# A delta-rule recurrence of 512 steps, taken in pairs of steps

## The chip, the cores and the metric

The kernel runs on the 8 cores of one Trainium2 chip. Each core computes one batch element of the output; the recurrence that opens layer 0 runs over all batches and is computed by every core. The metric is device time in microseconds (us) of the slowest core. The engines are TensorE (PE, and PEld for its weight loads), VectorE (DVE), ScalarE (ACT), GpSimd (POOL) and SyncE (SP).

## The reference, cut to what matters

The model has four layers. The change touches the attention half of layer 2, a delta rule with bounds on 16 heads of width 8:

```python
def step(state, qkv):
    q_t, k_t, v_t = qkv
    v_old = jnp.einsum('bhd,bhde->bhe', k_t, state)
    delta = jnp.clip(v_t - v_old, -CLAMP, CLAMP)
    update = jnp.clip(BETA * k_t[..., :, None] * delta[..., None, :], -CLAMP, CLAMP)
    state = state + update
    m = jnp.max(jnp.abs(state), axis=(-2, -1), keepdims=True)
    state = jnp.where(m > STATE_CAP, state * 0.9, state)
    o = jnp.clip(jnp.einsum('bhij,bhj->bhi', state, q_t), -CLAMP, CLAMP)
    return (state, o)
final_state, outs = jax.lax.scan(step, state0, (qT, kT, vT))
```

BETA is 0.9, CLAMP 1, STATE_CAP 10, and q and k have unit length within a head. A core has 512 steps. The other half of layer 2 is a mixture of 8 experts (128 to 512 to 128, GELU), whose result does not depend on the recurrence.

## The kernel before, in words

Every stage is a block of hand-written queues, one per engine, with semaphores between them; within an engine the order is the order of the source, and a barrier ends a stage. Layer 2 is threshold_routing, delta_project, delta_and_experts, delta_with_shrinking (entered only if a state comes near the cap) and delta_output.

**delta_project** (L1439, stage p2) makes k, q and v with 512 tokens in the free dimension and 128 lanes (head times 8) on the partitions. ScalarE moves them out of PSUM, and negates v into the row `r` (L1486). VectorE turns lengths into reciprocals (L1512) and multiplies (L1514), k first and then q. As soon as k is ready, TensorE spreads it with 8 products of 512 columns (L1476) into `keys`: for each of the 8 key components, the value of its head on every lane. ScalarE and VectorE copy 4 of these each (L1494, L1517). GpSimd prepares two small tables (L1457, L1459).

**delta_and_experts** (L1521, stage d2) runs the recurrence on VectorE and the experts on the other engines. Time is cut in 32 chunks of 16 steps. For a chunk GpSimd forms the products of all its keys with the keys of the same and of the next chunk (`outer`, L1659, 16 x 32 = 512 elements per lane), TensorE sums them within a head and multiplies by -BETA (L1680), and ScalarE copies the result into a ring of 6 (`gram`, L1719). In VectorE's queue a step s is:

- L1616 bounds r[t] to delta[t] (one element);
- one filler, an instruction of the work on the chunk before: the product of keys and deltas (`change`, L1576), 8 running sums that give the states (L1581), the largest state (L1583), and, for the chunk after this one, two products and two sums that give the share of the old state (L1595, L1600), added at L1625;
- L1630, a scan over two elements, adds gram times delta to r[t+1], all that the next step needs;
- L1637 adds the same for every later step of this chunk and the next (30 down to 15 elements, the delta as a scalar read by pointer).

L1616 waits for L1630 of the step before and L1630 for L1616 of its own step: a chain of two short instructions. L1637 and the filler stand in the gaps. GpSimd has, besides the outer products, one addition of 512 elements per expert (L1671) once ScalarE has scaled that expert's result (L1742); these are all the instructions that GpSimd has in the stage. TensorE and ScalarE take the outer products of 4 chunks after each expert. After the last step VectorE has the last chunk's states and a maximum over the 32 peaks (L1648).

## Time and profile before

| | us |
|---|---|
| median of 3 runs | 992.51 (992.48 to 994.51) |
| the profiled execution | 1001.6 |
| its span on the slowest core (core 7) | 999.4; the cores range from 983.7 to 999.4 |
| VectorE / TensorE / ScalarE / GpSimd busy on core 7 | 633.8 / 692.6 / 344.0 / 151.7 |
| recurrence: first bound to last bound | 486.7 to 744.7 |

The profile page gives busy time by engine and by group of instructions. The span's middle quarter, slices 20 to 30 of 40, is the recurrence. A group names the line, the engine, the operation, what is written and read, the shapes (partitions x elements), the count, the busy time and the mean of one. Where a group's mean lies above its median, some of its members took much longer.

### The profile page before, as it was taken

How to read it: one execution, taken by the hardware profiler on the slowest of the kernel's cores; microseconds unless marked ns; L12 is line 12 of the kernel's file. 1: busy time of each engine (PE TensorE's matmuls, PEld its weight loads, DVE VectorE, ACT ScalarE, POOL GpSimd, SP SyncE). 2: the span in 40 equal slices, each digit the busy share in tenths (PEclk: the TensorE clock that was granted, in tenths of full speed). 3: DMA queues.
4: the chain of work that ended last, by engine and by line, in shares of the span. 5: the costliest groups of instructions: out<-in, count | busy, mean ns of one | idle time of the engine just before them, and what ended most of it. 6: DMA issues, size and time to landing. Idle time of an engine off the chain costs nothing. (4 is left out here: it accounts for less than half of the span.)

```text
span 999.4 us, 13765 instructions; the slowest of 8 cores (983.7 to 999.4 us)
## 1 busy us (share of the span) xinstructions
PE 692.6 (69%) x3994; PEld 405.0 (41%) x3994; DVE 633.8 (63%) x3110; ACT 344.0 (34%) x795; POOL 151.7 (15%) x231
## 2 busy tenths in 40 slices
PE   1697999993388999824745355547304799995996
PEld 0343366662244566611213123224202456663564
DVE  4643465655624667343799999999994456741543
ACT  2233465553333555322311222022202335663321
POOL 0200044340011333110410221021101300000000
PEclk9998999996588588855865677758657768996899
DMA  4230000001170000023000000000002150000000
GB/s 118 73 66 1 1 1 2 2 2 27 26 168 1 1 2 1 2 86 89 0 1 1 0 1 1 1 1 1 1 0 65 40 160 1 2 2 1 1 1 11
DMA packets 32091, 23.94 MB, mean 24 GB/s; under 512 B 6368, under 2 KB 27776, under 8 KB 32016
## 3 DMA queue, kind: packets, MB, share of 16 engines
q1 hardware_dynamic: 32016, 23.05, 9.2%
q8 instruction: 33, 0.54, 0.2%
q14 instruction: 42, 0.34, 0.1%
HBM read 22.74 MB, written 0.30 MB: 23 GB/s over the span
## 5 line engine op out<-in xcount | busy, mean ns | idle before, releaser
L1637 DVE SCALAR_TENSOR_TENSOR l_steps<-d_gram,l_steps 128x30 f32<-128x30 f32 (+3 forms) x510 | 128.7, 252 | 0.2 <-issue 0.2
L1680 PE MATMUL ps<-d_outer,d_minus_beta 128*128 128x512 f32 (+1 forms) x64 | 54.7, 978 | 105.2 <-ACT d_gram L1719 65.3
L717 POOL TENSOR_SCALAR a_probs<-a_probs,a_rinv 128x512 f32<-128x512 f32 (+3 forms) x128 | 76.6, 612 | 154.2 <-DVE a_rinv L903 154.2
L1630 DVE TENSOR_TENSOR_SCAN l_steps<-d_gram,l_steps 128x2 f32<-128x2 f32 x511 | 85.7, 168 | 1.8
L1719 ACT ACTIVATE d_gram<-ps 128x512 f32<-128x512 f32 (+1 forms) x32 | 18.9, 591 | 177.5 <-DVE l_steps L1637 169.6
L1616 DVE TENSOR_SCALAR l_steps<-l_steps 128x1 f32<-128x1 f32 x512 | 74.4, 145 | 3.0 <-ACT d_gram L1719 2.9
L759 PE MATMUL ps<-a_KT,a_QT 64*128 64x512 f32 (+3 forms) x256 | 72.1, 624 | 2.4 <-ACT a_probs L830 1.0
L1680 PEld LDWEIGHTS ps<-d_outer,d_minus_beta 128*128 128x128 f32 x64 | 15.6, 285 | 139.7 <-issue 88.4
L1581 DVE TENSOR_TENSOR_SCAN l_states<-d_one,l_states,d_change 128x16 f32<-128x16 f32 x248 | 70.5, 284 | 0.3
L770 PE MATMUL ps<-ident,a_probs 128*128 128x128 f32 x416 | 64.9, 298 | 2.2 <-POOL a_probs L717 1.0
L770 PEld LDWEIGHTS ps<-ident,a_probs 128*128 128x128 f32 x416 | 47.6, 148 | 44.0 <-POOL a_probs L717 38.4
L890 DVE TENSOR_REDUCE a_top<-ps 128x1 f32<-128x512 f32 x64 | 41.4, 687 | 36.9 <-PE ps L759 36.9
L783 PE MATMUL ps<-a_PT,a_V 128*64 128x128 f32 x832 | 64.6, 297 | 0.0
L830 ACT ACTIVATE a_probs<-ps,a_top 128x512 f32<-128x512 f32 x64 | 43.4, 683 | 41.1 <-DVE a_top L890 41.1
L2406 ACT ACTIVATE a_PT<-ps 128x512 f32<-128x512 f32 (+1 forms) x96 | 45.4, 528 | 34.7 <-PE ps L2250 22.6
L783 PEld LDWEIGHTS ps<-a_PT,a_V 128*64 128x64 f32 x832 | 47.5, 145 | 12.6 <-issue 12.5
L885 DVE CUSTOM_DVE_ANT_0 a_biased<-ps,bias,a_null_s 128x128 f32<-128x128 f32 (+3 forms) x64 | 32.7, 548 | 27.0 <-PE ps L759 27.0
L830 ACT ACTIVATE a_probs<-a_biased,a_top 128x128 f32<-128x128 f32 (+3 forms) x64 | 35.4, 554 | 41.0 <-DVE a_top L885 40.8
L1659 POOL TENSOR_TENSOR d_outer<-l_key 128x512 f32<-128x512 f32 (+1 forms) x32 | 32.9, 1038 | 60.6 <-PE ps L1680 37.0
L1705 PEld LDWEIGHTS ps<-l_w,d_hT 128*128 128x128 f32 x256 | 38.8, 239 | 8.2 <-issue 5.6
L918 DVE COPY a_PT<-ps 128x512 f32<-128x512 f32 (+3 forms) x64 | 37.1, 580 | 7.7 <-PE ps L770 7.7
L1705 PE MATMUL ps<-l_w,d_hT 128*128 128x128 f32 x256 | 38.1, 320 | 2.2 <-ACT d_hT L1732 2.2
(403 smaller groups left out, 1387.5 us busy)
## 6 DMA issues: line engine op xcount, KB each, us to landing
bias_rows<-table SPq DMA_DIRECT2D x16, 256.0 KB, 9.9
l_w<-in_L_ffn_W_dram SPq DMA_DIRECT2D x16, 256.0 KB, 5.0
g_x<-in_all_latents_dram SPq DMA_DIRECT2D x8, 256.0 KB, 4.7
l_wg<-in_L_ffn_wg_dram SPq DMA_DIRECT2D x8, 192.0 KB, 5.2
l_wu<-in_L_ffn_wu_dram SPq DMA_DIRECT2D x8, 192.0 KB, 5.0
l_wd<-in_L_ffn_wd_dram SPq DMA_DIRECT2D x8, 192.0 KB, 5.2
a_wq<-in_L_attn_Wq_dram SPq DMA_DIRECT2D x2, 512.0 KB, 3.6
a_wo<-in_L_attn_Wo_dram SPq DMA_DIRECT2D x2, 512.0 KB, 7.3
```

Of the source, the lines that this page charges most:

```text
L717: nc.gpsimd.tensor_scalar(probs[:, n % PROBS, 0:width], probs[:, n % PROBS, 0:width], rinv[:, n:n + 1], 1.0, ALU.mult, ALU.mult).then_inc( ...
L759: nc.tensor.matmul(c.ps[n % S_BANKS][:, 0:a.keys(m) * P], queries, keys, start=True, stop=True).then_inc(scored, 1)
L770: last = nc.tensor.transpose(c.ps[T_BANK + side][:, k * P:(k + 1) * P], probs[:, n % PROBS, k * P:(k + 1) * P], c.ident[:])
L783: last = nc.tensor.matmul(c.ps[O_BANK + group % 2][DH * side:DH * (side + 1), (m % GROUP) * P:(m % GROUP + 1) * P], a.values(w, m, side, k ...
L830: nc.scalar.activation(probs[:, n % PROBS, 0:width], src, ACT.Exp, bias=top[:, n:n + 1], scale=-1.0 if a.bias is not None else 1.0, accum_ ...
L1581: pieces.append(lambda d=d, start=start: nc.vector.tensor_tensor_scan(k.states[:, j, d, :], one[:], change[:, d, :], start, ALU.mult, ALU. ...
L1616: chain.mark(nc.vector.tensor_scalar(share, k.r[:, t:t + 1], -CLAMP, CLAMP, ALU.max, ALU.min))
L1630: chain.mark(nc.vector.tensor_tensor_scan(pair(S + t + 1, S), row[:, s:s + 2], pair(t, 2 * S + 1), 0.0, ALU.mult, ALU.add))
L1637: last = nc.vector.scalar_tensor_tensor(out=k.r[:, rest], in0=row[:, s + 2:n], scalar=share, in1=k.r[:, rest], op0=ALU.mult, op1=ALU.add)
L1680: nc.tensor.matmul(c.ps[gram_banks[j % 2]][:, 0:CHUNK * width(j)], minus_beta[:], outer[:, j % 2, :, 0:width(j)], start=True, stop=True).t ...
L1705: last = nc.tensor.matmul(c.ps[4 + d % 2][:, q * P:(q + 1) * P], hT[:, d % 2, f, q * P:(q + 1) * P], k.w2[:, d, f, :], start=f == 0, stop= ...
L2406: nc.scalar.activation(PT[:, late % 2, hl, part_at[part]:part_at[part] + widths[part]], c.ps[exp_banks[n % 3]][:, 0:widths[part]], ACT.Exp ...
```

## The change

Two steps are taken as one couple. `keys` and a new `key3` hold three columns per couple, [-k0, c k0, k1], where c is BETA times the product of the couple's two keys in a head, and a new table `terms` holds, for each of 256 couples, three groups of 7 terms, with a table `bounds` beside it. One scan over the 21 elements of a couple (state = min(term - state, bound)) sums the terms and yields both bounded deltas. Its terms are written by three instructions: a small product of 6 elements that gives the share of the couple just finished (on the chain), and two scalar_tensor_tensor of 42 down to 21 elements, one per delta, that add the shares of the couple before that to all later couples ("one pair late"). Their reads of the sums and their writes are 7 words apart.

Of the work on the chunk before, GpSimd takes `change` and the product for the base (now from sums of the changes, `weights_of`), plus a small copy; VectorE keeps the 8 running sums, one sum over `change` (136 elements) and one for the base (216 elements, inner step 24 words). The peaks per chunk go; one maximum over all 4096 states stands at the end. The outer products come in halves of a chunk (8 x 48 and 8 x 36 elements, a ring of 8), and the experts' addition in pieces of 128 elements, one per chunk. delta_project builds the tables.

```diff
-WINDOW = 2 * CHUNK
-RING = 6
-PIECES = 2
-PER_EXPERT = CHUNKS // E
+PAIR = CHUNK // 2
+HALF = PAIR // 2
+COUPLES = S // 2
+RING = 8
+LAST_A, LAST_B, SUM_A, SUM_B, BASE, CUT = 1, 2, 3, 4, 5, 6
+SLOTS = 7
+OPEN = 1e30
+ROOT_BETA = 0.9 ** 0.5
...
-        self.steps = sb("steps", [P, 3, S])
-        self.delta = self.steps[:, 0, :]
-        self.r = self.steps[:, 2, :]
+        self.terms = sb("terms", [P, COUPLES, 3, SLOTS])
+        self.bounds = sb("bounds", [P, COUPLES, 3, SLOTS])
+        self.key3 = sb("key3", [P, COUPLES, 3])
+        self.start3 = sb("start3", [P, COUPLES, 3])
+        self.minus_beta = sb("minus_beta", [P, P])
...
+                pool.wait_ge(filled, 1)
+                nc.gpsimd.tensor_scalar(k.spread[:], k.spread[:], ROOT_BETA, None, ALU.mult).then_inc(scaled_up, 1)
+                nc.gpsimd.memset(bounds[:], OPEN).then_inc(cleared, 1)
+                nc.gpsimd.memset(terms[:], 0.0).then_inc(cleared, 1)
+                pool.wait_ge(cleared, 2)
+                nc.gpsimd.memset(bounds[:, :, 0, BASE:], CLAMP).then_inc(opened, 1)
+                nc.gpsimd.memset(bounds[:, :, 2, BASE:], CLAMP).then_inc(opened, 1)
+                nc.gpsimd.memset(bounds[:, :, 1, 0:1], 0.0).then_inc(opened, 1)
+                nc.gpsimd.memset(terms[:, :, 1, 0:1], OPEN).then_inc(opened, 1)
...
-                for d in range(DN):
-                    nc.tensor.matmul(c.ps[d][:], k.spread[:, d, :], k.key[:], start=True,
-                                     stop=True).then_inc(spread_made, 1)
+                for n, (d, part) in enumerate(halves):
+                    if n >= 8:
+                        pe.wait_ge(dve_spread if n % 2 else act_spread, n // 2 - 3)
+                    nc.tensor.matmul(c.ps[n % 8][:, 0:3 * rows3], k.spread[:, d, :],
+                                     key3[:, part * rows3:(part + 1) * rows3, :].rearrange("p n c -> p (n c)"),
+                                     start=True, stop=True).then_inc(spread_made, 1)
...
+                dve.wait_ge(linked, 1)
+                chain.mark(nc.vector.tensor_scalar(link[:, 0, :], c.ps[5][:, 0:COUPLES], -1.0, None, ALU.mult))
+                chain.link(nc.vector.tensor_copy(link[:, 1, :], c.ps[5][:, 0:COUPLES]))
+                for t, src in ((key3, k.key), (start3, k.v)):
+                    first, second = couples(src[:])[:, :, 0:1], couples(src[:])[:, :, 1:2]
+                    chain.mark(nc.vector.tensor_scalar(t[:, :, 0:1], first, -1.0, None, ALU.mult))
+                    chain.mark(nc.vector.tensor_copy(t[:, :, 2:3], second))
+                    chain.wait()
+                    nc.vector.tensor_tensor(t[:, :, 1:2], link[:, 0, :].unsqueeze(2), first, ALU.mult).then_inc(mixed, 1)
+                dve.wait_ge(mixed, 3)
+                dve.wait_ge(opened, 4)
+                chain.mark(nc.vector.tensor_tensor(bounds[:, :, 1, BASE:], link[:, 0, :].unsqueeze(2).broadcast_to([P, COUPLES, 2]),
+                                                   link[:, 1, :].unsqueeze(2).broadcast_to([P, COUPLES, 2]), ALU.max))
+                chain.mark(nc.vector.tensor_copy(terms[:, :, :, BASE:BASE + 1].rearrange("p n g o -> p n (g o)"), start3[:]))
...
+                def later(p, at):
+
+                    j, i = divmod(p, PAIR)
+                    u, row = 2 * j + i // HALF, 2 * (i % HALF) + (at == SUM_B)
+                    lo, last = columns(u)
+                    n = last - (i + 2)
+                    if n <= 0:
+                        return None
+                    coefs = gram[:, u % RING, row, 3 * (i + 2 - lo):3 * (last - lo)].rearrange("p (n c) -> p n c", c=3)
+                    sums = terms[:, p + 2:p + 2 + n, :, at:at + 1].rearrange("p n g o -> p n (g o)")
+                    own = terms[:, p, 2 if at == SUM_B else 0, CUT:CUT + 1]
+                    return nc.vector.scalar_tensor_tensor(out=sums, in0=coefs, scalar=own, in1=sums, op0=ALU.mult,
+                                                          op1=ALU.add)
...
+                def weights_of(j):
+
+                    return nc.vector.tensor_reduce(change[:, (j + 1) % 4, :, CHUNK:CHUNK + 1],
+                                                   change[:, j % 4], AX, ALU.add)
 
                 def base_of(j):
 
-                    pieces = []
-                    per = DN // PIECES
-                    for i in range(PIECES):
-                        part = slice(i * per, (i + 1) * per)
-                        end = k.states[:, j, part, CHUNK - 1:CHUNK]
-                        pieces.append(lambda part=part, end=end: nc.vector.tensor_tensor(
-                            given[:, part], k.keys[:, part, (j + 2) * CHUNK:(j + 3) * CHUNK],
-                            end.broadcast_to([P, per, CHUNK]), ALU.mult))
-                    for i in range(PIECES):
-                        part = slice(i * rows, (i + 1) * rows)
-                        pieces.append(lambda part=part: nc.vector.tensor_reduce(
-                            base[:, part], given[:, :, part].rearrange("p d t -> p t d"), AX, ALU.add))
-                    return pieces
-
-                nc.vector.tensor_scalar(minus_beta[:], k.same_head[:], -BETA, None, ALU.mult).then_inc(marked, 1)
-                chain.link(nc.vector.memset(one[:], 1.0))
+                    return nc.vector.tensor_reduce(
+                        terms[:, (j + 2) * PAIR:(j + 3) * PAIR, :, BASE:BASE + 1].rearrange("p n g o -> p n (g o)"),
+                        given[:].rearrange("p d n c -> p n c d"), AX, ALU.add)
...
+                    for i in range(PAIR):
+                        p = j * PAIR + i
+                        if i % HALF == 0:
+                            dve.wait_ge(gram_copied, min(2 * j + i // HALF + 1, halves))
+                        line = terms[:, p].rearrange("p g s -> p (g s)")
+                        last = nc.vector.tensor_tensor_scan(line, line, bounds[:, p].rearrange("p g s -> p (g s)"), 0.0,
+                                                            ALU.subtract, ALU.min)
+                        if i == PAIR - 1:
+                            last.then_inc(scanned, 1)
+                        else:
+                            chain.mark(last)
+                        cut_at = chain.n
+                        if p > 0:
+                            first = later(p - 1, SUM_A)
+                            if first is not None:
+                                chain.mark(first)
+                            second = later(p - 1, SUM_B)
+                            if second is not None:
+                                if (p - 1) % HALF == HALF - 1:
+                                    second.then_inc(half_done, 1)
+                                else:
+                                    chain.mark(second)
+                        if i == PAIR - 1:
+                            dve.wait_ge(scanned, j + 1)
+                        else:
+                            dve.wait_ge(dve_done, cut_at)
+                        if p + 1 < COUPLES:
+                            u, row = 2 * j + i // HALF, 2 * (i % HALF)
+                            at = 3 * (i + 1 - columns(u)[0])
+                            chain.mark(nc.vector.tensor_tensor(
+                                terms[:, p + 1, :, LAST_A:LAST_B + 1].rearrange("p g s -> p s g"),
+                                gram[:, u % RING, row:row + 2, at:at + 3],
+                                cut(p, 1).rearrange("p o s -> p (o s)").unsqueeze(2).broadcast_to([P, 2, 3]), ALU.mult))
+                        next_ready = chain.n
+                        if j > 0:
+                            if i == 1:
+                                dve.wait_ge(changed, j)
+                                weights_of(j - 1).then_inc(stated, 1)
+                            if i == 4 and j < CHUNKS - 1:
+                                dve.wait_ge(gave, 2 * j)
+                                base_of(j - 1).then_inc(based, 1)
+                            for d in states_at.get(i, ()):
+                                chain.mark(states_of(j - 1, d))
+                        if p + 1 < COUPLES:
+                            dve.wait_ge(dve_done, next_ready)
+                            if p > 0 and (p - 1) % HALF == HALF - 1:
+                                dve.wait_ge(half_done, (p - 1) // HALF + 1)
+                            if i == PAIR - 1 and 1 <= j < CHUNKS - 1:
+                                dve.wait_ge(based, j)
...
+                nc.vector.tensor_reduce(top[:], k.states[:].rearrange("p j d t -> p (j d t)"), AX, ALU.max,
+                                        apply_absolute_value=True).then_inc(over_found, 1)
...
+                for j in range(CHUNKS + QB):
+                    for u in (2 * j + RING, 2 * j + RING + 1):
+                        if u < halves:
+                            outers(u)
+                    if j < CHUNKS:
+                        pool.wait_ge(scanned, j + 1)
+                        nc.gpsimd.tensor_tensor(
+                            change[:, j % 4, :, 0:CHUNK].rearrange("p d (n two) -> p d n two", two=2),
+                            outer_columns(j),
+                            cut(j * PAIR, PAIR).unsqueeze(1).broadcast_to([P, DN, PAIR, 2]),
+                            ALU.mult).then_inc(changed, 1)
+                    if j < CHUNKS - 2:
+                        if j >= 1:
+                            pool.wait_ge(based, j)
+                        after = slice((j + 2) * PAIR, (j + 3) * PAIR)
+                        nc.gpsimd.tensor_copy(given[:, DN], k.start3[:, after]).then_inc(gave, 1)
+                        pool.wait_ge(stated, j + 1)
+                        nc.gpsimd.tensor_tensor(
+                            given[:, 0:DN], k.keys[:, :, after, :],
+                            change[:, (j + 1) % 4, :, CHUNK:CHUNK + 1].unsqueeze(3).broadcast_to([P, DN, PAIR, 3]),
+                            ALU.mult).then_inc(gave, 1)
```

## Rows read from the trace of the kernel before

**Rows 1.** Page, parts 1 and 2: busy time by engine; VectorE's busy tenths in 40 slices.

```profile
PE 692.6 (69%) x3994; PEld 405.0 (41%) x3994; DVE 633.8 (63%) x3110; ACT 344.0 (34%) x795; POOL 151.7 (15%) x231
...
DVE  4643465655624667343799999999994456741543
```

**Rows 2.** Busy time of each engine (instructions) in the recurrence stretch, core 7.

```profile
486.70:744.90 258.20, 117.99 (x382) 65.30 (x380) 254.96 (x1993) 46.53 (x96) 40.10 (x38) 0.69 0.00 1
```

**Rows 3.** Groups by line and shape, VectorE, 486 to 749 us (busy us, mean ns).

```profile
L1600 DVE TENSOR_REDUCE d_base<-d_given 128x8 f32<-128x64 f32 x60 | 14.8, 247 | 0.0
L1595 DVE TENSOR_TENSOR d_given<-l_keys,l_states 128x64 f32<-128x64 f32 x60 | 12.8, 212 | 0.0
...
L1576 DVE TENSOR_TENSOR d_change<-l_keys,l_steps 128x128 f32<-128x128 f32 x32 | 9.0, 282 | 0.1
L1583 DVE TENSOR_REDUCE d_peak<-l_states 128x1 f32<-128x128 f32 x32 | 8.7, 273 | 0.0
...
L1637 DVE SCALAR_TENSOR_TENSOR l_steps<-d_gram,l_steps 128x30 f32<-128x30 f32 x31 | 7.5, 243 | 0.2 <-issue 0.2
...
L1637 DVE SCALAR_TENSOR_TENSOR l_steps<-d_gram,l_steps 128x15 f32<-128x15 f32 x31 | 7.1, 228 | 0.0
...
L1648 DVE TENSOR_REDUCE d_top<-d_peak 128x1 f32<-128x32 f32 x1 | 0.2, 186 | 0.0
```

**Rows 4.** Single lines on VectorE: duration ns min/median/max, first and last start.

```profile
L1581 DVE TENSOR_TENSOR_SCAN l_states<-d_one,l_states,d_change x248: 230/241/1268, 507.6 to 747.2; 128x16 f32<-128x16 f32 x124
L1581 DVE TENSOR_TENSOR_SCAN l_states<-d_one,d_change x8: 175/183/1045, 499.9 to 503.6; 128x16 f32<-128x16 f32 x8
...
L1630 DVE TENSOR_TENSOR_SCAN l_steps<-d_gram,l_steps x511: 129/148/1041, 486.9 to 744.5; 128x2 f32<-128x2 f32 x171
...
L1616 DVE TENSOR_SCALAR l_steps<-l_steps x512: 134/146/156, 486.7 to 744.7; 128x1 f32<-128x1 f32 x171
```

**Rows 5.** VectorE in order of time, one step with no filler (start us, us).

```profile
708.54 0.14 DVE L1616 TENSOR_SCALAR l_steps<-l_steps 128x1 f32<-128x1 f32 x1
708.72 0.16 DVE L1630 TENSOR_TENSOR_SCAN l_steps<-d_gram,l_steps 128x2 f32<-128x2 f32 x1
708.80 0.23 DVE L1637 SCALAR_TENSOR_TENSOR l_steps<-d_gram,l_steps 128x15 f32<-128x15 f32 x1
708.95 0.15 DVE L1616 TENSOR_SCALAR l_steps<-l_steps 128x1 f32<-128x1 f32 x1
```

**Rows 6.** All engines in order of time, where GpSimd meets VectorE, twice.

```profile
501.87 1.04 POOL L1659 TENSOR_TENSOR d_outer<-l_key 128x512 f32<-128x512 f32 x1 [3.55 <-PE ps L1680]
501.91 1.04 DVE L1581 TENSOR_TENSOR_SCAN l_states<-d_one,d_change 128x16 f32<-128x16 f32 x1
...
710.59 1.31 DVE L1637 SCALAR_TENSOR_TENSOR l_steps<-d_gram,l_steps 128x27 f32<-128x27 f32 x1
710.59 1.26 POOL L1671 TENSOR_TENSOR g<-g,d_weighted 128x512 f32<-128x512 f32 x1 [4.41 <-ACT d_weighted L1742]
```

**Rows 7.** Groups by line and shape, GpSimd, whole span (busy us, mean ns).

```profile
L1659 POOL TENSOR_TENSOR d_outer<-l_key 128x512 f32<-128x512 f32 x31 | 32.3, 1052 | 60.6 <-PE ps L1680 37.0 <-SPq L1568 23.6
L1671 POOL TENSOR_TENSOR g<-g,d_weighted 128x512 f32<-128x512 f32 x8 | 10.1, 1262 | 149.3 <-ACT d_weighted L1742 149.3
...
L1459 POOL MEMSET l_gather<- 128x1024 f32 x1 | 1.0, 951 | 0.0
L1659 POOL TENSOR_TENSOR d_outer<-l_key 128x256 f32<-128x256 f32 x1 | 0.6, 608 | 0.0
```

**Rows 8.** All engines in order of time, the projection stage before the recurrence.

```profile
471.04 0.69 DVE L1514 TENSOR_TENSOR l_key<-p_raw_k,p_length 128x512 f32<-128x512 f32 x1
...
471.84 9.43 PE L1476 MATMUL ps<-l_key,l_spread 128*128 128x512 f32 x16 [4.20 <-DVE l_key L1514]
...
475.49 0.69 DVE L1514 TENSOR_TENSOR l_q<-p_raw_q,p_length 128x512 f32<-128x512 f32 x1
...
481.30 0.69 DVE L1517 COPY l_keys<-ps 128x512 f32<-128x512 f32 x1 [1.03 <-PE ps L1476]
```

320 lines of the change are left out of this document (153 added, 167 removed).

## Prediction

> **What bounds the kernel now.** I read the busy time first, then the recurrence alone. By the page no engine fills the span [rows 1], but VectorE's digits stand at 9 or more from the 21st slice to the 30th, and in the recurrence stretch, 258.2 us of 999.4, VectorE is busy 254.96 us, while GpSimd has 40.1 us in 38 instructions [rows 2]. So VectorE's queue sets the length of this stage; TensorE and ScalarE follow it.
>
> Next the queue itself. In a step without a filler the bound (L1616) starts at 708.54, the scan (L1630) at 708.72, the long update (L1637) at 708.80, the next bound at 708.95: 0.41 us a step [rows 5]. Two readings of these four rows carry the sum. An instruction that waits for nothing starts 0.08 us before the one in front of it ends (scan 0.16 long, next start after 0.08; update 0.23 long, next after 0.15), so its place in the queue is its duration less 0.08. One that waits for a result starts 0.04 after its end (0.14 long, next start after 0.18).
>
> Last, the outliers. L1616 has 512 instances, all within 134 to 156 ns; L1630 has a median of 148 and a maximum of 1041, the running sums (L1581) medians of 183 and 241 and maxima of 1045 and 1268 [rows 4]. The timeline shows why: the running sum at 501.91 lasts 1.04 us beside a GpSimd product that runs from 501.87 for 1.04, and the update at 710.59 lasts 1.31 us beside a GpSimd addition of 1.26 [rows 6]. The VectorE instruction loses 1.04 - 0.18 = 0.86 and 1.31 - 0.24 = 1.07, on average some 0.25 less than GpSimd's duration (0.18 and 0.19 in these two, more where the product begins under an instruction that is not held). L1616 reads one tensor and is never held; what is held reads two. So a GpSimd instruction in this stage is not beside the chain, it is in it. With 30 products at 1.04 - 0.25 = 0.79 and 8 additions at 1.01 the stalls are 31.8 us, and the chain alone is (258.2 - 31.8) / 32 = 7.08 us a chunk, 0.44 a step.
>
> **VectorE's own queue after the change.** Per couple of steps: a scan of 21, two updates with a pointer scalar, one product of 6.
>
> - Scan. From 2 elements (148) to 16 (183) [rows 4] are 2.5 ns an element; 21 give 0.196 us, a place of 0.12.
> - Updates. From 15 to 30 elements 228 to 243 ns [rows 3]: 1.0 ns each on 213. The new ones have 42 down to 21, mean 31.5, but read and write 7 words apart. The nearest row on steps is L1600, 64 elements at 16 words: 247 ns, where reductions of 32 and 128 adjacent elements take 186 and 273, which puts 64 at 215 [rows 3]; 0.5 ns an element for one stepped stream. Two stepped streams: between 1.0 (nothing) and 2.0 (both in full); I take 1.75. Duration 0.268, place 0.19, twice 0.38 (bounds 0.33 and 0.39).
> - Product. Two-input products take 212 ns for 64 and 282 for 128 [rows 3], so 0.15 for 6; the next scan waits for it: 0.15 + 0.05 = 0.20. The scan's own result is covered by the two updates.
>
> Bare couple 0.12 + 0.38 + 0.20 = 0.70 (0.64 to 0.73), against 0.82 for two bare steps. The wait after the product hides 0.13 us of filler. Beyond that, per chunk: the sum over 136 elements 0.20 - 0.13 = 0.07; three places with two running sums (241 ns [rows 4], a place of 0.16 each) 3 x 0.19 = 0.57; two places with one, 2 x 0.03 = 0.06; the sum of 216 for the base at 1.4 ns (L1600's rate, 247 less a fixed 157) 0.46 long, 0.38 - 0.13 = 0.25. Together 0.95. A chunk is 8 x 0.70 + 0.95 = 6.55 us (6.02 to 7.04): 32 x (6.55 - 7.08) = **-17 us** (-34 to -1). Fewer instructions, but the two pointer updates cost more than the bounds that go.
>
> On that reduction the Trainium skill (Vector Engine (DVE) Microarchitecture Reference, "5.2 Measured stream behaviour on trn2") speaks against the change: it gives 2.5 ns a column where a stream steps 24 words every element, which is the inner step of the base. By it that sum would last 0.70 us and the stage be 32 x 0.24 = 7.7 us longer, 1019 in place of 1011; L1600's 1.4 ns is at 16 words, and no row has 24.
>
> **GpSimd's instructions, in the chain by the reading above.** Its rates: outer products 1052 ns for 512 and 608 for 256, 1.73 ns an element on 0.165; additions 1262 for 512, so 2.14 on the same fixed part [rows 7]. Per chunk after: outer products of 384 (0.83) and 288 (0.66), less 0.25 each: 0.58 + 0.41; the product `change`, 128 elements, 0.42: 0.17; the product for the base, 192 elements, 0.50 to 0.58: 0.30; the addition, 128 elements, 0.45: 0.20; the copy of 24 is shorter than 0.25: 0. Sum 1.66 us, against 31.8 / 32 = 0.99 before: **+21.5 us**. Bounds: 0.72 a chunk (-9) if each half costs 0.36, as the product of 256 would (0.61 less 0.25), and the others nothing; 2.1 (+36) if the short ones are let off only half of the 0.25. Why more, when two products leave VectorE? On VectorE they cost a place of 0.20 and twice 0.13, mostly hidden behind the chain's wait; on GpSimd they stop the chain for longer than that, and the outer products grow from 512 to 672 elements a chunk, since each couple carries three columns, and pay a fixed part twice.
>
> A second rule to weigh: the Trainium skill (GPSIMD Engine Reference, "Performance pitfalls for Q7 kernels") has reads with a step over 8 bytes at half as much again per element. `change` reads the deltas 14 and 21 words apart; with it that product lasts about 0.53, stalls 0.28, and the sum is 3.5 us larger. No row of this trace has such a read on GpSimd.
>
> Queue order on GpSimd: behind `change` stand the copy, the base product (after VectorE's second couple), the addition, two outer products, some 2.9 us of work in a chunk of 8.2, so VectorE's waits for `changed` (second couple) and `gave` (fifth) find them done. The gram ring of 8 halves is 4 chunks ahead. I count nothing for these waits.
>
> **The projection stage.** Now TensorE begins to spread the key at 471.84, 0.1 us after k is ready (471.04 + 0.69); 8 products of 512 columns take 9.43; the last copy starts at 481.30 and lasts 0.69 [rows 8]. After, it needs `key3`, which stands behind q in VectorE's queue: q is ready at 475.49 + 0.69 = 476.2; between come a product of 256 (0.42 by the rate above, 0.5 with steps), two link rows (0.85) and three instructions for key3 (1.45): 479.0, or 7.1 later. Then 16 products of 384 columns, 6144 instead of 4096: 9.43 x 1.5 = 14.1 if the added columns run at the mean rate of the old ones, 11.8 if at twice that rate, as the mean holds TensorE's lower clock level too; I take 13. End 479.0 + 13 + 0.5 = 492.5 against 482.0: **+10.5 us** (8 to 13). GpSimd's two fills of 5376 elements at 951 / 1024 ns [rows 7] are 5 us each and end before VectorE asks for them.
>
> **The end.** `change` of the last chunk is on GpSimd, 0.2 more than now; a maximum over 4096 elements at 0.91 ns is 3.9, against 0.27 and 0.19 (L1583, L1648) [rows 3]: **+3.7 us**.
>
> **Sum.** -17 + 21.5 + 10.5 + 3.7 = +18.7. The profiled execution took 1001.6 for a span of 999.4; its VectorE stretch is the same length whatever the clock of TensorE, so the difference carries over to the median: 992.5 + 18.7 = **1011 us**.
>
> **Rivals.**
>
> - A, the other side: halves and short instructions of GpSimd stall VectorE far less than long ones, because most of a short one is the 0.25 that holds nobody. Place: `change`, base, addition, outer halves. Price 0.72 us a chunk: -17 - 9 + 14.2 = -11.8, 981 us. It decides below 1.02 us of stall a chunk. For it: GpSimd's fixed part weighs more in short ones. Against: 0.25 is already taken off each. 0.15.
> - B, steps of 7 words cost nothing: chunk 6.02, -34 + 21.5 + 14.2 = +2, 994.5 us. For it: L1630 reads and writes pairs 512 and 1024 words apart and still takes 148. 0.10.
> - C, stepped streams cost in full (7.04 a chunk) and short stalls keep half of the 0.25 (2.1): -1 + 36 + 14.2 = +49, 1041 us at its far end. For it: no row has an update with two stepped streams, and none a GpSimd instruction under 256 elements in this stage. 0.13.
> - D, a wait turns up: VectorE reaches `changed` or `gave` before GpSimd, which itself waits until VectorE lets go of what they share; 0.3 us a chunk, +10, 1021. 0.10.
> - E, the change doesn't do what it says: the table's scan lets a state near the cap through and the step-by-step branch runs, with many barriers for each of 512 steps, milliseconds. 0.01.
> - The forecast, 1000 to 1023: 0.51.
>
> A measurement of this kernel can tell about 0.2% (2 us) from no change. Faster by more: A and the lower edge of B, 0.17. Within: most of B and the edge of A, 0.07. Slower: 0.76. The range reaches from A's upper half to most of C, 985 to 1036, and leaves out about 0.08 on the left and 0.08 on the right.
>
> **What the profile after would show.** Right: VectorE's scan of 21 at about 0.20; updates 0.25 to 0.28; clean chunks of 6.5 us; some instructions of 0.4 to 0.8 us beside each GpSimd one; recurrence about 263 us; projection 10 longer; a reduction of about 4 us at the end. Wrong: GpSimd instructions with no long VectorE instruction beside them (A), updates at 0.245 (B), VectorE idle ahead of the sums (D).

## The result, and the profile after

The changed kernel takes 1013.9 us (median of 4 runs, 1012.09 to 1016.56) where the kernel before takes 993.07 in the same comparison: a ratio of 1.021, 95% interval 1.0184 to 1.0236, 20.8 us slower. The forecast was 1011. In some executions of any kernel here the cores of one die show a lower granted clock and the time is some per cent longer; the ratios leave these executions out.

Measured on the cores, the loss has three places. The stretches are: projection, from that stage's first VectorE instruction to the first bound or scan of the recurrence; recurrence, to the last one; end, to the instruction that decides on the step-by-step branch. Each is the median of eight cores; for the recurrence these lie within 0.6 us of each other. For the projection they lie within 2.6 before; after, seven lie from 41.0 to 42.7 and one is at 36.9, for a reason that experiment 4 gives.

| | projection | recurrence | end | sum |
|---|---|---|---|---|
| before | 27.8 | 257.6 | 4.2 | 289.6 |
| after | 42.5 | 260.4 | 8.6 | 311.5 |
| difference | +14.7 | +2.8 | +4.4 | +21.9 |
| predicted | +10.5 | +4.5 | +3.7 | +18.7 |

The page, parts 1 and 2 (busy time, and the busy tenths of VectorE and GpSimd in 40 slices):

```profile
PE 718.2 (71%) x4076; PEld 430.9 (43%) x4076; DVE 655.1 (65%) x2459; ACT 354.9 (35%) x830; POOL 224.2 (22%) x386
...
DVE  4643466656424677427799999999994556741543
...
POOL 0200044330011334123433333333321300000000
```

VectorE has 2459 instructions for 3110 [rows 1], and is busy longer. GpSimd has gone from 151.7 to 224.2 us. The busy times in the recurrence, in the columns of [rows 2]:

```profile
490.50:751.00 260.50, 150.20 (x445) 93.34 (x444) 258.85 (x1327) 56.30 (x127) 96.36 (x180) 0.75 0.00 1
```

GpSimd is busy 96.36 us in 180 instructions, where it was 40.10 in 38, and VectorE is at 258.85 of 260.5. A queue with a third fewer instructions fills the same time. The groups by line and shape on VectorE, from 487 to 757 us (busy us, mean ns), answer to [rows 3]:

```profile
L1641 DVE TENSOR_TENSOR_SCAN l_states<-d_one,l_states,d_change 128x16 f32<-128x16 f32 x248 | 79.1, 349 | 0.1
L1688 DVE TENSOR_TENSOR l_terms<-d_gram,l_terms 128x6 f32<-128x6 f32 x255 | 61.2, 240 | 0.0
L1664 DVE TENSOR_TENSOR_SCAN l_terms<-l_terms,l_bounds 128x21 f32<-128x21 f32 x256 | 47.6, 186 | 4.1 <-ACT d_gram L1809 2.7
...
L1651 DVE TENSOR_REDUCE l_terms<-d_given 128x24 f32<-128x216 f32 x30 | 18.7, 623 | 0.0
L1636 DVE SCALAR_TENSOR_TENSOR l_terms<-d_gram,l_terms 128x42 f32<-128x42 f32 x62 | 14.8, 281 | 0.2 <-issue 0.2
...
L1636 DVE SCALAR_TENSOR_TENSOR l_terms<-d_gram,l_terms 128x21 f32<-128x21 f32 x62 | 12.2, 237 | 0.0
...
L1714 DVE TENSOR_REDUCE d_top<-l_states 128x1 f32<-128x4096 f32 x1 | 4.4, 4420 | 0.0
```

The scan of 21 elements (L1664) is short, 186 ns with its stalls. The two L1688 and L1641 are not what their sizes ask for: 240 ns for six elements, 349 for a running sum that had a clean median of 241 [rows 4]. The base's sum (L1651) lasts 623 ns, which no stall explains, since its 30 instances lie between 615 and 628. The same view for GpSimd, answering to [rows 7] (the small copy, L1750, is left out):

```profile
L1727 POOL TENSOR_TENSOR d_outer<-l_key 128x384 f32<-128x384 f32 x31 | 25.7, 828 | 26.1 <-SPq L1620 23.4 <-PE ps L1770 2.6
L1741 POOL TENSOR_TENSOR d_change<-l_keys,l_terms 128x128 f32<-128x128 f32 x32 | 20.6, 645 | 116.4 <-DVE l_terms L1664 116.4
L1727 POOL TENSOR_TENSOR d_outer<-l_key 128x288 f32<-128x288 f32 x31 | 20.6, 664 | 0.1
L1752 POOL TENSOR_TENSOR d_given<-l_keys,d_change 128x192 f32<-128x192 f32 x30 | 17.8, 593 | 46.0 <-DVE d_change L1646 46.0
L1759 POOL TENSOR_TENSOR g<-g,d_weighted 128x128 f32<-128x128 f32 x32 | 14.2, 449 | 0.0
```

And VectorE and GpSimd in order of time in the middle of the stage (start us, us; the pattern of [rows 6] again), first where they meet, then two couples of which GpSimd has nothing:

```profile
642.04 0.19 DVE L1664 TENSOR_TENSOR_SCAN l_terms<-l_terms,l_bounds 128x21 f32<-128x21 f32 x1
...
642.15 0.74 DVE L1636 SCALAR_TENSOR_TENSOR l_terms<-d_gram,l_terms 128x39 f32<-128x39 f32 x2
642.21 0.59 POOL L1752 TENSOR_TENSOR d_given<-l_keys,d_change 128x192 f32<-128x192 f32 x1 [1.52 <-DVE d_change L1646]
642.76 0.45 POOL L1759 TENSOR_TENSOR g<-g,d_weighted 128x128 f32<-128x128 f32 x1
642.80 0.43 DVE L1688 TENSOR_TENSOR l_terms<-d_gram,l_terms 128x6 f32<-128x6 f32 x1
643.15 1.51 DVE L1641 TENSOR_TENSOR_SCAN l_states<-d_one,l_states,d_change 128x16 f32<-128x16 f32 x2
643.17 1.45 POOL L1727 TENSOR_TENSOR d_outer<-l_key 128x384 f32<-128x384 f32 x2
...
644.59 0.17 DVE L1664 TENSOR_TENSOR_SCAN l_terms<-l_terms,l_bounds 128x21 f32<-128x21 f32 x1
644.68 0.45 DVE L1636 SCALAR_TENSOR_TENSOR l_terms<-d_gram,l_terms 128x36 f32<-128x36 f32 x2
...
645.05 0.15 DVE L1688 TENSOR_TENSOR l_terms<-d_gram,l_terms 128x6 f32<-128x6 f32 x1
645.13 0.23 DVE L1641 TENSOR_TENSOR_SCAN l_states<-d_one,l_states,d_change 128x16 f32<-128x16 f32 x1
645.29 0.17 DVE L1664 TENSOR_TENSOR_SCAN l_terms<-l_terms,l_bounds 128x21 f32<-128x21 f32 x1
```

Two updates that last 0.45 us when alone last 0.74 beside the base product; the product of 6 elements 0.43 instead of 0.15 beside the addition; two running sums 1.51 instead of 0.38 beside two outer products. With `change` at 639.88, which makes the product at 640.05 last 0.51 instead of 0.16, a chunk loses 0.28 + 0.27 + 1.13 + 0.35 = 2.03 us. Two clean scans, 644.59 and 645.29, are 0.70 apart with one filler between them. Eight such distances, one for each place in a chunk, sum to 6.34 us; two of the places always meet a GpSimd instruction here, and theirs are the distances with the stall taken off. With the stalls, 6.34 + 2.03 = 8.37 is the chunk that repeats in the trace (8.38).

The projection stage and the first instructions behind it, in order of time, beside [rows 8]:

```profile
452.60 4.58 POOL L1476 MEMSET l_bounds<- 128x5376 f32 x1
...
456.38 5.60 DVE L1542 TENSOR_SCALAR p_length<-p_length 128x512 f32<-128x512 f32 x1 [5.06 <-ACT p_length L1519]
457.12 4.58 POOL L1477 MEMSET l_terms<- 128x5376 f32 x1
...
465.40 0.69 DVE L1545 TENSOR_TENSOR l_key<-p_raw_k,p_length 128x512 f32<-128x512 f32 x1
...
470.31 0.69 DVE L1545 TENSOR_TENSOR l_q<-p_raw_q,p_length 128x512 f32<-128x512 f32 x1
...
472.27 0.50 DVE L1558 TENSOR_TENSOR l_key<-p_link,l_key 128x256 f32<-128x256 f32 x1
...
472.87 13.46 PE L1504 MATMUL ps<-l_key,l_spread 128*128 128x384 f32 x32 [5.05 <-issue]
...
486.36 0.56 DVE L1567 COPY l_keys<-ps 128x384 f32<-128x384 f32 x1 [0.73 <-PE ps L1504]
```

TensorE begins to spread the key at 472.87, 25.0 us after the stage's first VectorE instruction (447.89); before, it was 14.5. The line to look at is the second: the maximum over 512 lengths lasts 5.60 us. It lies beside GpSimd's two table fills.

### The profile page after: what moved, and what is told of

It is laid out like the page before. It is cut to its first block and busy times, and to the rows that moved or that the text cites. A ratio compares the mean times of both kernels' runs of the same rounds, so it can differ in the third digit from the quotient of the medians.

```text
span 1011.6 us, 13652 instructions; the slowest of 8 cores (1000.5 to 1011.6 us)
## 1 busy us (share of the span) xinstructions
PE 718.2 (71%) x4076; PEld 430.9 (43%) x4076; DVE 655.1 (65%) x2459; ACT 354.9 (35%) x830; POOL 224.2 (22%) x386
## 5 line engine op out<-in xcount | busy, mean ns | idle before, releaser
L1770 PE MATMUL ps<-d_outer,l_minus_beta 128*128 128x384 f32 (+2 forms) x128 | 68.4, 678 | 95.0 <-POOL d_outer L1727 94.5
L1636 DVE SCALAR_TENSOR_TENSOR l_terms<-d_gram,l_terms 128x42 f32<-128x42 f32 (+3 forms) x508 | 120.3, 278 | 0.2 <-issue 0.2
L1809 ACT ACTIVATE d_gram<-ps 128x384 f32<-128x384 f32 (+1 forms) x64 | 28.5, 445 | 186.1 <-DVE l_terms L1636 178.5
L1770 PEld LDWEIGHTS ps<-d_outer,l_minus_beta 128*128 128x128 f32 x128 | 30.4, 268 | 121.9 <-POOL d_outer L1727 116.1
L1641 DVE TENSOR_TENSOR_SCAN l_states<-d_one,l_states,d_change 128x16 f32<-128x16 f32 x248 | 79.1, 349 | 0.1
L890 DVE TENSOR_REDUCE a_top<-ps 128x1 f32<-128x512 f32 x64 | 41.4, 686 | 36.9 <-PE ps L759 36.9
L1688 DVE TENSOR_TENSOR l_terms<-d_gram,l_terms 128x6 f32<-128x6 f32 x255 | 61.2, 240 | 0.0
L1727 POOL TENSOR_TENSOR d_outer<-l_key 128x384 f32<-128x384 f32 (+1 forms) x64 | 45.9, 736 | 26.2 <-SPq L1620 23.4
L1782 PE MATMUL ps<-xnT,l_w 128*128 128x512 f32 x64 | 50.6, 887 | 0.0
L1664 DVE TENSOR_TENSOR_SCAN l_terms<-l_terms,l_bounds 128x21 f32<-128x21 f32 x256 | 47.6, 186 | 4.1 <-ACT d_gram L1809 2.7
L1741 POOL TENSOR_TENSOR d_change<-l_keys,l_terms 128x128 f32<-128x128 f32 x32 | 20.6, 645 | 116.4 <-DVE l_terms L1664 116.4
```

What stands on the lines that cost most here:

```text
L1636: return nc.vector.scalar_tensor_tensor(out=sums, in0=coefs, scalar=own, in1=sums, op0=ALU.mult, op1=ALU.add)
L1641: return nc.vector.tensor_tensor_scan(k.states[:, j, d, :], one[:], change[:, j % 4, d, 0:CHUNK], start, ALU.mult, ALU.add)
L1664: last = nc.vector.tensor_tensor_scan(line, line, bounds[:, p].rearrange("p g s -> p (g s)"), 0.0, ALU.subtract, ALU.min)
L1688: chain.mark(nc.vector.tensor_tensor(terms[:, p + 1, :, LAST_A:LAST_B + 1].rearrange("p g s -> p s g"), gram[:, u % RING, row:row + 2, at: ...
L1770: nc.tensor.matmul(c.ps[gram_banks[u % 2]][:, 0:n], k.minus_beta[:], outer[:, u % 2, :, 0:3 * (last - lo)], start=True, stop=True).then_in ...
L1782: nc.tensor.matmul(c.ps[j % 4][:], k.w1[:, e, f * P:(f + 1) * P], c.xnT[:, 0, :], start=True, stop=True).then_inc(up_done, 1)
```

## The experiments

Ratios are against the kernel before, run in turn with each kernel on the same chip. In the session of experiments 9 to 12 the whole times of one kernel scattered by 1 to 6% (the kernel before: 1002 to 1040 us); the stretches did not, and carry the reading.

### 1. The two products back on VectorE

```diff
-                        nc.gpsimd.tensor_tensor(
-                            change[:, j % 4, :, 0:CHUNK].rearrange("p d (n two) -> p d n two", two=2),
...
-                        nc.gpsimd.tensor_tensor(
-                            given[:, 0:DN], k.keys[:, :, after, :],
...
+                            if i == 0:
+                                change_of(j - 1).then_inc(changed, 1)
+                            if i == 3 and j < CHUNKS - 1:
+                                dve.wait_ge(stated, j)
+                                given_of(j - 1)
```

> The changed kernel with the products of the chunk before (change, the base product, the small copy) back on VectorE as fillers; GpSimd keeps outer products and additions. Theory (a GpSimd instruction that reads memory stops the chain for its length less some 0.25 us): the two products cost 0.35 and 0.28 us of stall a chunk in the changed kernel's trace, and as fillers 0.07 and 0.35, so the chunk falls from 8.38 to about 8.17 and the time from 1013.9 to about 1007. Rival (GpSimd's work is hidden, and the loss is elsewhere): the fillers come on top, 0.42 us a chunk, 1027.

Measured: ratio 1.0138 (1.0112 to 1.0163), so 0.7% less than the change; recurrence 256.8 for 260.4 and end 7.3 for 8.6. So VectorE does two products more and is faster. The sign is the theory's, the size a little over half: 3.6 us in the recurrence, where the working gave 6.7 (32 chunks of 0.21). Moving them to GpSimd was a loss.

### 2. Outer products that read nothing

```diff
-                    nc.gpsimd.tensor_tensor(
-                        outer[:, u % 2, :, 0:n],
...
+                    nc.gpsimd.memset(outer[:, u % 2], 0.0).then_inc(outer_ready, 1)
```

> The changed kernel with every outer product on GpSimd replaced by a fill of 768 zeros of about the same length (0.72 us), which reads nothing. The gram values are zero, so later numbers differ from the reference's; every other instruction is as before. Theory, by the traces: what is held are VectorE's instructions with two inputs, so what they share with GpSimd is a way of reading, and a fill stops nobody; outer products cost 1.13 us of stall a chunk, the chunk falls to about 7.25 and the time to about 978. The Trainium skill (SBUF — State Buffer, "Who interferes with whom") says that a VectorE instruction with two inputs contends with a GpSimd one that reads and not with one that only writes. Rival (any GpSimd instruction holds VectorE, or the stall comes from semaphores between the two): no change, 1010 to 1014.

With false grams the states pass the cap and the step-by-step branch runs, so the whole time (4.1 ms) says nothing; the recurrence is over by then. It took 226.9 us for 260.4, 33.5 less, where 36 was expected. GpSimd is as busy as before in that place (733 ns a fill, against 828 and 664). The trace at that place in a chunk:

```profile
621.22 1.41 POOL L1727 MEMSET d_outer<- 128x768 f32 x2
621.22 0.39 DVE L1641 TENSOR_TENSOR_SCAN l_states<-d_one,l_states,d_change 128x16 f32<-128x16 f32 x2
621.52 0.17 DVE L1664 TENSOR_TENSOR_SCAN l_terms<-l_terms,l_bounds 128x21 f32<-128x21 f32 x1
621.62 0.45 DVE L1636 SCALAR_TENSOR_TENSOR l_terms<-d_gram,l_terms 128x36 f32<-128x36 f32 x2
```

Two fills, 1.41 us, and the two running sums beside them last 0.39 as if alone; beside two outer products they lasted 1.51. So it is neither GpSimd's activity nor the semaphores between the engines, but its reads. The run bears out the Trainium skill here (SBUF — State Buffer, "Who interferes with whom"): a VectorE instruction with two SBUF inputs contends with a GpSimd instruction that reads SBUF, not with one that only writes it.

### 3. Updates over adjacent elements

```diff
-                    sums = terms[:, p + 2:p + 2 + n, :, at:at + 1].rearrange("p n g o -> p n (g o)")
+                    sums = dense[:, int(at == SUM_B), 0:n, :]
```

> The changed kernel with the two updates of each couple reading and writing the same number of elements side by side in a scratch tile instead of 7 words apart in the table of terms. The sums don't reach the table, so the numbers are not the reference's. By the prediction's term (0.268 us with steps, 0.245 without) the chunk falls by 16 x 0.023 = 0.37 us and the time by 12 us to 1002. By the changed kernel's trace (two updates of 42 elements in 0.47 us, two of 21 in 0.39) steps cost about 0.01 us an update: 5 us, 1009. Rival (steps are free): 1014.

Again only the recurrence counts: 251.4 for 260.4, 9.0 us. The update's line (min/median/max ns) in this kernel,

```profile
L1637 DVE SCALAR_TENSOR_TENSOR d_dense<-d_gram,l_terms,d_dense x508: 197/233/848, 494.5 to 744.3; 128x42 f32<-128x42 f32 x21, 128x39 f32<-128x39 f32 x21, 128x33 f32<-128x33 f32 x21, 128x30 f32<-128x30 f32 x21
```

and the same line of the changed kernel:

```profile
L1636 DVE SCALAR_TENSOR_TENSOR l_terms<-d_gram,l_terms x508: 202/256/851, 491.6 to 750.4; 128x42 f32<-128x42 f32 x21, 128x39 f32<-128x39 f32 x21, 128x33 f32<-128x33 f32 x21, 128x30 f32<-128x30 f32 x21
```

The medians are 23 ns apart, the term as it was sized; 508 of them would be 12 us, of which 9 show.

### 4. The table fills moved out of the projection stage

The two fills go into the routing stage ahead (`threshold_routing`), and the wait for them leaves `delta_project`:

```diff
+            @block.gpsimd
+            def _(pool):
+                pool.wait_ge(ready, 1)
+                nc.gpsimd.memset(k.bounds[:], OPEN).then_inc(cleared, 1)
+                nc.gpsimd.memset(k.terms[:], 0.0).then_inc(cleared, 1)
...
-                dve.wait_ge(opened, 4)
```

> The changed kernel with GpSimd's fills of the two tables moved from the projection stage into the routing stage, after its last softmax step, where VectorE is idle and the stage waits for weight transfers to be issued. Theory: in the changed kernel's trace the maximum over 512 lengths lasts 5.60 us beside the two fills of 4.58, instead of 0.42, and everything behind it in VectorE's queue is late by 5.2 us; without them 1013.9 - 5.2 = 1009. Rival (the long instruction overlaps something that is late anyway, as TensorE's spreading of the key): 1013 to 1014.

Ratio 1.0178 (1.0159 to 1.0197); projection 37 for 42.5 on the median core, recurrence 260.5. In order of time:

```profile
446.19 4.58 POOL L1343 MEMSET l_bounds<- 128x5376 f32 x1 [10.74 <-DVE l_weight L1406]
...
449.04 0.69 DVE L1409 COPY g<-ps 128x512 f32<-128x512 f32 x1 [2.92 <-PE ps L1370]
...
467.07 0.43 DVE L1547 TENSOR_SCALAR p_length<-p_length 128x512 f32<-128x512 f32 x1 [4.98 <-ACT p_length L1524]
```

The maximum is back at 0.43 us, on all eight cores. The copy at 449.04, which reads PSUM, has its usual 0.69 beside a fill. So a fill that reads nothing held an instruction with one input, though it did not hold the running sums with two inputs in experiment 2. It is a second way of being held. What sets the held one apart may be its speed, 512 elements in 0.43 us where L1514 takes 0.69 for as many [rows 8]; no run changes that alone. The Trainium skill (SBUF — State Buffer, "Who interferes with whom") has such a case: copy and tensor_scalar can enter a mode with two ports, which contends with GpSimd for the whole instruction.

Whether the maximum is held turns on which gets in first. On the slowest core, and on three others, it starts while the first fill runs, and the second fill still gets in ahead of it; on three more it starts just behind the second fill. On core 6 it gets in between the two:

```profile
451.70 0.77 DVE L1542 TENSOR_SCALAR p_length<-p_length 128x512 f32<-128x512 f32 x1 [5.38 <-ACT p_length L1519]
...
452.13 4.86 POOL L1477 MEMSET l_terms<- 128x5376 f32 x1
```

There the maximum lasts 0.77 us, the fill is the one that is longer (4.86 for 4.58), and the projection takes 36.9 us instead of 41.0 to 42.7. Over the seven kernels that keep the fills in this stage, 13 of 56 cores went that way. So the median core of such a kernel moves by up to 3 us for no other reason (39.5 us in experiment 2's kernel, with the same stage).

### 5. The kernel before, its outer products on ScalarE

```diff
...
+                    for s in range(CHUNK):
+                        t = j * CHUNK + s
+                        last = nc.scalar.activation(outer[:, j % 2, s, 0:width(j)], steps(k.key, j, width(j)), ACT.Copy,
+                                                    scale=k.key[:, t:t + 1])
+                    last.then_inc(outer_ready, 1)
```

> The kernel before (single steps) with the outer products of chunks 6 to 31 made by ScalarE, 16 scaled copies of a row for each, instead of one GpSimd product; the first six and the additions stay on GpSimd. Theory (a GpSimd instruction is in the chain): 26 stalls of 0.79 us go, 20.6 us, so the recurrence falls from 257.6 to 237 us and the kernel to 0.979 of the kernel before. Risk: ScalarE needs 16 x 0.2 us a chunk beside 1.5 us of its own work, which fits in 7.1 us; if it does not fit, VectorE waits for the gram and the time rises. Rival (GpSimd's instructions cost nothing beside the chain): no change.

Ratio 0.9796 (0.9776 to 0.9816); recurrence 237.2, 20.4 us less, with 20.6 expected. ScalarE pays 86.9 us for it, where GpSimd paid some 27. One instruction lasts 332 ns, but they overlap, and each takes 86.9 / 400 = 217 ns of ScalarE's time, near the 200 assumed. VectorE waits for the gram once, 1.9 us ahead of its first step, and never after:

```profile
L1728 ACT ACTIVATE d_outer<-l_key 128x32 f32<-128x32 f32 x400 | 86.9, 332 | 0.0
```

### 6. And its additions on TensorE

```diff
-                        nc.gpsimd.tensor_tensor(c.g[:], c.g[:], weighted[:, (e - 1) % 2],
-                                                ALU.add).then_inc(added, 1)
...
+                    nc.tensor.matmul(c.ps[5][:], c.ident[:], weighted[:, d % 2].rearrange("p q d -> p (q d)"),
+                                     start=d == 0, stop=d == E - 1).then_inc(added, 1)
```

> The kernel before with the outer products of chunks 6 to 31 on ScalarE and the eight additions of the experts' results summed up by TensorE in PSUM, added once at the end by VectorE. GpSimd has only the first six outer products. Theory: another 8 x 1.03 = 8.2 us less than with the outer products moved alone, recurrence 229 us, ratio 0.970. Rival: no change against the kernel before.

Ratio 0.9707 (0.9687 to 0.9727); recurrence 229.0, 8.2 us less, as expected. With the six stalls that are left (4.7) taken off, a chunk of single steps is 7.01 us clean on average over the stage; the prediction had 7.08, worked out in the same way. This average holds the first chunk, which has no fillers. From the same step of one chunk to that of the next, where nothing is held, it is 7.11 us.

### 7 and 8. Pairs with GpSimd out of the way

Number 7 gives the changed kernel both cures of 5 and 6; number 8 gives it experiment 1's edit too.

> The changed kernel (pairs) with the outer products after the first eight halves on ScalarE and the additions summed up by TensorE; the two products of the chunk before and the small copy stay on GpSimd. Theory: of 2.03 us of stall a chunk 1.40 go over 28 of 32 chunks, about 40 us: recurrence 220 us, ratio 1.021 - 0.040 = 0.981. Rival (GpSimd costs nothing): no change against the changed kernel.

> The changed kernel with nothing on GpSimd in the recurrence but the first eight halves of outer products: outer products on ScalarE, additions on TensorE, the products of the chunk before on VectorE. Set beside the same cut of the kernel before it shows what pairs of steps are worth by themselves. By the changed kernel's clean durations a chunk is 6.34 + 0.5 = 6.84 us against 7.08: recurrence 219 against 229, but projection and end are 18 us longer, ratio about 0.978. Rival (pairs are worth more once nothing stops them): recurrence under 210 us, ratio under 0.970.

Both miss: ratios 0.9919 (0.99 to 0.9939) and 0.991 (0.989 to 0.993), recurrence 227.7 and 227.8, 8 to 9 us over the expectation, and an end of 12 to 15 us. That two kernels with different VectorE queues have the same length suggests that VectorE is not the bound. The waits in number 8 (who waited for whom: us in total, times, longest):

```profile
PEld ps L1766 <- ACT d_outer L1823: 113.3, 56, 4.7
...
ACT d_hT L1837 <- PE ps L1783: 27.0, 31, 1.4
...
DVE l_terms L1677 <- ACT d_gram L1813: 12.1, 11, 3.0
```

ScalarE makes the outer products of a chunk only after that chunk's GELU, TensorE sums them only after that, and the next GELU waits for TensorE's product behind the sum: one round trip a chunk. VectorE waits 12.1 us for the gram, 3.0 of them ahead of its first scan and 9.1 from the 20th chunk on. Where it doesn't wait, its chunk is 6.85 us (17 in a row, 15 of them from 6.83 to 6.87), as worked out (6.84).

### 9. Number 8 with four buffers, and both cures of the projection

```diff
-        outer = st.sb("outer", [P, 2, CHUNK // 2, wide])
+        outer = st.sb("outer", [P, 4, CHUNK // 2, wide])
...
+                    for each, ahead in ((outers, 2), (copies, 0)):
+                        for u in (2 * j + RING + ahead, 2 * j + RING + ahead + 1):
```

> The changed kernel with nothing on GpSimd in the recurrence but the first eight halves of outer products, both cures of the projection stage, and the outer products made one chunk further ahead (four buffers instead of two). Theory: with nothing on GpSimd but two buffers the recurrence stood at 228, the same with or without the two products on VectorE, because ScalarE and TensorE waited for each other in turn and VectorE waited 12 us for the gram; its own chunks were 6.85 us. With four buffers the recurrence is 32 x 6.85 less the short first chunks, 217, projection 33.5, end 9 (12 to 15 before, as the experts ran late): sum 260 against 289.5 in the kernel before, ratio 0.970. Rival (VectorE was the bound anyway): recurrence 227.

Recurrence 217.4, projection 33.6, end 7.4, sum 258 where 260 was expected; ratio 0.9635 (0.9549 to 0.9722). VectorE now waits for the gram once, at the start, and ScalarE's wait for TensorE ahead of the GELU has gone from 27.0 us to 1.0:

```profile
DVE l_terms L1691 <- ACT d_gram L1827: 3.0, 1, 3.0
...
ACT d_hT L1853 <- PE ps L1797: 1.0, 2, 0.5
```

The 10 us that the recurrence lost are the buffers' and the earlier order's, as the cures of the projection leave it alone (260.5 us in experiments 4 and 10).

### 10. key3 ahead of q

```diff
+                reciprocal_lengths(0, "k", k.key)
...
+                thirds(key3, k.key)
+                dve.wait_ge(linked, 1)
...
+                reciprocal_lengths(1, "q", k.q)
```

> The changed kernel with both cures of the projection stage: GpSimd's table fills in the routing stage, and VectorE makes key3, start3 and the tables before it turns to q's reciprocal. Theory: TensorE's spreading of the key waits for key3, which stands behind q's maximum, reciprocal and product (0.42 + 3.35 + 0.69 us) in VectorE's queue; with the fills gone the projection is 5 us shorter (37 against 42.5 from its first VectorE instruction to the first scan), with key3 ahead another 3.7: 33.5; recurrence unchanged at 260.4; ratio 1.021 - 0.009 = 1.012. Rival (the spread of 6144 columns and VectorE's copies are the bound, and q's work now delays the copies): 37, no better than the fills alone.

Projection 34.6 on the median core, 2.4 less than with the fills alone (3.7 expected); recurrence 260.5. The ratio, 1.014 (0.9979 to 1.0301), tells nothing here. The serial order was the reason for a part of the delay. The rest would be the 6144 columns in place of 4096, which no run tests.

### 11. The tile of base products turned

```diff
-        given = st.sb("given", [P, DN + 1, PAIR, 3])
+        given = st.sb("given", [P, PAIR, 3, DN + 1])
...
```

> The changed kernel with the tile of base products turned so that VectorE's sum over 216 elements reads adjacent words, and GpSimd writes 9 words apart. Theory: the sum lasts 0.623 us with a step of 24 words, 2.16 ns an element on a fixed 0.157; with adjacent words 0.91 ns, 0.35 us, and since this couple has no slack left the whole 0.27 us shows: 30 x 0.27 = 8 us off the recurrence, 252.4, if GpSimd's product is no longer than its 0.592. Rival (GpSimd pays for the stepped write and stalls VectorE by as much): recurrence 258 to 260.

Recurrence 252.8, 7.6 us less (8 expected); ratio 1.016 (1.0036 to 1.0285). GpSimd's product is 608 ns where it was 593, VectorE's sum 365 where it was 623:

```profile
L1752 POOL TENSOR_TENSOR d_given<-l_keys,d_change 128x192 f32<-128x192 f32 x30 | 18.2, 608 | 45.2 <-DVE d_change L1646 45.2
...
L1651 DVE TENSOR_REDUCE l_terms<-d_given 128x24 f32<-128x216 f32 x30 | 11.0, 365 | 0.0
```

### 12. Number 9 with the turned tile

> The one with nothing on GpSimd, both projection cures and four buffers, and with the tile of base products turned so that the sum reads adjacent words; its product is now VectorE's and writes 9 words apart. Theory: 0.27 us less for the sum, up to 0.12 more for the product's stepped write: 30 x 0.15 to 0.27 = 5 to 8 us less than without the turn, recurrence 210, ratio about 0.963. Single steps with nothing on GpSimd stand at 0.971, so this would be the first version in which pairs are the better.

Recurrence 211.2, projection 33.6, end 7.4: 252.2 us, against 289.6 before and 261.1 for single steps without GpSimd (27.8 + 229.0 + 4.3, experiment 6). It is the shortest of all, 9 us below the single steps and 6 below experiment 9; its whole time scattered too much for a ratio (963 to 1000 us). The best ratio with a narrow interval is experiment 6's, 0.9707, and it has no pairs in it.

| experiment | recurrence | expected |
|---|---|---|
| 1 products back | 256.8 | about 254 |
| 2 fills | 226.9 | 224 |
| 3 adjacent | 251.4 | 248 or 255 |
| 5 outer products on ScalarE | 237.2 | 237 |
| 6 and additions on TensorE | 229.0 | 229 |
| 7, 8 pairs, GpSimd out of the way | 227.7, 227.8 | 220, 219 |
| 9 with four buffers | 217.4 | 217 |
| 10 key3 ahead of q | 260.5 | 260.4 |
| 11 turned | 252.8 | 252.4 |
| 12 all | 211.2 | 210 |

## Why the prediction was right

**The reading that carried it.** "A GpSimd instruction in this stage is not beside the chain, it is in it" came from three kinds of rows: a line whose 512 instances never vary (L1616, one input), lines whose maximum is seven times their median, and a timeline that puts the long ones beside GpSimd's [rows 4, 6]. Experiments 5 and 6 tested it in the kernel before: 26 products and 8 additions moved away gave 20.4 and 8.2 us, 0.78 and 1.03 each where the prediction had 0.79 and 1.01. Experiment 2 showed that it is the reads.

**VectorE's queue.** Predicted 6.55 us a chunk, measured 6.34 clean; a chunk of single steps was predicted at 7.08 and is 7.11 (experiment 6). So the saving was some 25 us and not 17. The bare couple was right on the updates (23 ns for the steps, experiment 3) and slightly high on the scan (176 ns median for 196). The base's sum was too low: 0.46 predicted, 0.623 measured, 2.16 ns an element on L1600's fixed part. Experiment 11 put a price of 7.6 us on its step. The Trainium skill (Vector Engine (DVE) Microarchitecture Reference, "5.2 Measured stream behaviour on trn2") has 2.5 ns a column for both sources, or the destination alone, stepping 24 words. Taken for this sum, which reads a single source, that is an estimate of 0.70 us, twice as near as the row at 16 words (0.08 off for 0.16). The range that the prediction gave for the chunk, 6.02 to 7.04, is wider than its terms for the couple: 0.12 + 0.33 + 0.20 and 0.12 + 0.39 + 0.20 are 0.65 and 0.71, which with the 0.95 make 6.15 to 6.63. The rest would have to lie in the other terms, and the prediction does not say in which.

**The stalls.** Predicted 1.66 us a chunk, measured 2.03. The outer products: 1.13 for 0.99, as the part that holds nobody was about 0.18 each and not 0.25. `change`: 0.35 for 0.17, since it lasts 0.65 (median) for 0.42. By the Trainium skill (GPSIMD Engine Reference, "Performance pitfalls for Q7 kernels"), where reads with a step over 8 bytes cost half as much again per element, the estimate was 0.53. The trace agrees in the first and the last chunk (0.53 and 0.54) and not in its median. The addition 0.27 for 0.20, the base product 0.28 for 0.30. Over the stage, the outer products are the 33.5 us of experiment 2 and the others 32 x 0.62 + 30 x 0.28 = 28, together 62; in the kernel before, the stalls are 20.4 + 8.2 + 4.7 = 33 (experiments 5 and 6). So +28 us or so where +21.5 stood. The two misses inside the recurrence, 8 too little saved and 7 too little lost, nearly cancel; that the stretch came out at +2.8 for +4.5 is partly luck.

**The projection** was the term that was mis-sized: +10.5 predicted, +14.7 measured. The working held in its two large parts: from the maximum's start to the spread's start VectorE spent 6.7 us more apart from the stall (7.1 predicted), and the spread took 13.46 us (13 predicted). The step that failed is the sentence that GpSimd's two fills "are 5 us each and end before VectorE asks for them". They are (4.58) and they do, yet the fills held an instruction of VectorE that has nothing to do with the tables, for 5.2 us on the slowest core. Experiment 4 took 5.5 back on the median core. One to two and a half microseconds came the other way, for which the sum had counted nothing; 1.2 of it is the shorter time from the last copy's start to the first step (4.2 us for 5.4).

The sentence "what is held reads two" had a row against it in the trace of the kernel before (start us, us):

```profile
457.61 1.66 DVE L1501 COPY l_same_head<-l_of_head 128x128 f32<-128x128 f32 x1
458.24 0.95 POOL L1459 MEMSET l_gather<- 128x1024 f32 x1
```

A copy with one input lasts 1.66 us on all eight cores and ends 0.08 us after GpSimd's fill, where an instruction on as many elements right behind it (L1507) takes 0.28. No run moves that fill, so that it holds the copy is not shown; but it was a reason to ask what a fill does.

**The end**: +4.4 for +3.7. The maximum over 4096 takes 4.42 us for the 3.9 worked out. The last chunk's running sums are held too, beside the last `change` and the last additions on GpSimd.

**The rivals.** A (short instructions hold nobody) falls with the timeline: they cost 0.27 to 0.35 each. B and C, steps free or at full price, fall with experiment 3: the price is between. D, a wait on `changed` or `gave`, doesn't occur in the changed kernel. It did turn up, in another place, when everything else was cured (experiments 7 and 8): the gram. E did not happen.

**What the change itself is worth.** Pairs are an improvement by themselves: 6.85 us a chunk with all of the chunk's own work on VectorE, against 7.11 for single steps, and 6.65 with the turned tile. What lost the 21 us stood around them: two products put where they stop the chain, a wider outer product in the same place, 14.7 us in the projection (5.8 are left with both cures), and a sum that walks 24 words a step.

## What to carry to other kernels

Before moving work from VectorE to GpSimd, look in the trace for VectorE instructions whose maximum lies far above their median, and lay GpSimd's timeline beside them: where the kept instructions had two SBUF inputs here, nearly all the time of GpSimd's reading instructions was added to VectorE's, and ScalarE and TensorE were better places for such work, ScalarE even at three times the cost. Price a moved instruction by what it stops, not by its engine's load. And a preparation that is "early enough" can still be in the way; ask what runs beside it.
